# One-hot compares of a segment count: from sixteen 128-wide compares a group to two bulk compares over a 64 by 64 split

## Chip, cores, metric

One core of one Trainium2 chip runs the whole program. The metric is the device time of one execution in microseconds (us). Engines are named as in the profile: PE (TensorE), PEld (its weight loads), DVE (VectorE), ACT (ScalarE), POOL (GpSimd), SP (SyncE, which issues DMAs here).

## What is computed

A graph layer and a mixture-of-experts layer over 3125 nodes of 256 features. The parts that matter here:

```python
h = jax.nn.relu(feat @ W_pool.T + b_pool)
m = h[src] * weight                                   # 53125 edges, sorted by dst
neigh = jax.ops.segment_max(m, dst, num_segments=n)
deg = jax.ops.segment_sum(jnp.ones(...), dst, num_segments=n)
neigh = jnp.where((deg > 0)[:, None], neigh, 0)
return feat @ W_self.T + b_self + (neigh @ W_neigh.T + b_neigh)
```

Then x + that, a layer norm, a top-2 router over 8 experts, and per expert `gelu(x @ W1 + b1) @ W2 + b2`.

## The kernel before

**Stages.** (1) 0 to 60 us: x is normalised, h = relu(xn @ Wp + bp) is computed for 25 tiles of 128 nodes and stored in DRAM (`h_rows`). (2) 60 to 610 us, the edge stage. (3) Some steps that join segments, then 25 tiles of `neigh @ Wn`, the second norm and the router. (4) From about 713 us, 56 tiles of tokens go through the experts.

**The edge stage.** The 53125 edges lie as 128 partitions by 416 columns; a column is one step, 16 steps are a group, there are 26 groups. In each step POOL gathers 128 rows of h by an indirect DMA (L617), ACT multiplies them by the edge weight into `run` (L760), and DVE takes the running maximum with the row before, restarted where the destination changes (L1020). SP stores `run` to DRAM in quarters of a group (L513). In 33 of the 416 columns h is computed in place from x instead (functions `early`), so that POOL has 383 gathers: 16 in group 0, 15 in groups 1 to 17, 14 afterwards.

**Counting.** The degree of each node is counted with one-hots. A destination d is split into d mod 128 and d div 128. DVE makes per step a one-hot of 128 columns, `oh_lo` (L1031), and per group one of 16 by 32, `oh_hi` (L1030), by comparing with an iota in bf16 in SBUF (`iota_b`). At the end of a group PE adds 16 products of the two into a 128 by 32 table in PSUM (L1314). After the last group the table goes to SBUF (L1057, `deg`), two matmuls make prefix sums and totals (L1332, L1333), and DVE turns them into the index of each node's last edge (L1064 to L1073, `end_i`), which the gathers of stage 3 read (L648).

**Beside it.** In the edge stage x @ Ws is computed one tile a group (L1014, L1281 to L1301, L1042), and in groups 0 to 16 the expert weights are loaded and split into two f16 parts (DVE L927 to L968, ACT L728).

**Order.** Every engine has its own program, written out by hand, with semaphores between them. On DVE (function `body`) two groups make one iteration: iteration 0 is written out, iterations 1 to 7 are a hardware loop (with the weight split), iteration 8 is written out, 9 to 11 are a second hardware loop, 12 is written out. The first loop's body has 277 instructions of all kinds, the second's 236. POOL's gather of step s of a group waits until ACT has scaled step s of the group before, and its first gather of a group for the group's indices, which DVE copies in step 1 of the group before (L1025).

Of the kernel before, what the change touches and what calls it, by code (L numbers as in the profile page):

```python
# [24 lines left out]
BF16 = mybir.dt.bfloat16  # L25
# [3 lines left out]
ALU = mybir.AluOpType  # L29
ACT = mybir.ActivationFunctionType  # L30
AX = mybir.AxisListType

P = 128
N, D = 3125, 256
KD = D // P
NT = -(-N // P)
TAIL = N - (NT - 1) * P
E = 53125
COLS = 416
ETAIL = E - (P - 1) * COLS  # L40
G = 16
# [47 lines left out]
def gnn_moe(nc, x, src, dst, ew, Wp, bp, Ws, bs, Wn, bn, Wg, bg, W1, b1, W2, b2, out):  # L89
    ctx = ExitStack()  # L90
    with ctx:
        def sb(name, shape, dt=F32):
            return ctx.enter_context(nc.sbuf_tensor(name, shape, dt))
# [20 lines left out]
        at = [B1_AT]  # L114
# [17 lines left out]

        gath = carve([G, D])
        run = carve([2, G, D])
        iota_b = carve([P], BF16)
        oh_lo = carve([G, P], BF16)
        oh_hi = carve([G, 32], BF16)
        src_i = carve([COLS + G], I32)
        dst_i = carve([COLS], I32)
        lo_f = carve([COLS])  # L140
        hi_f = carve([COLS], BF16)
        w_e = carve([COLS])
        flag = carve([COLS])
# [107 lines left out]
        mean, var = mean_var[:, :, 0], mean_var[:, :, 1]  # L251
        rstd = sb("rstd", [P, NT + 1])
        tmp = sb("tmp", [P, NT + 1])
        deg = sb("deg", [P, NT])
        dmask = sb("dmask", [P, NT])
        dcum = sb("dcum", [P, NT])
        end_f = sb("end_f", [P, NT])
# [14 lines left out]
        queue = sb("queue", [P, 4, MOE_TILES])  # L272
        bnd = sb("bnd", [P, 4, NEXP])
        q_tok = sb("q_tok", [P, MOE_TILES], I32)
        zrow = sb("zrow", [P, 32])
        tab_e = sb("tab_e", [1, MOE_TILES + RING])
        pack_f = sb("pack_f", [1, TURNS])
        packs = sb("packs", [1, TURNS], I32)
# [7 lines left out]
        s_st = sem("statistics_taken")  # L286
        s_x = sems("x_loaded", 5)
        s_wp, s_ld = sem("pool_weights_loaded"), sem("small_inputs_loaded")
        CONSTANTS = 7
        s_srcz = sem("source_pads_set")  # L290
        s_edge, s_src = sem("edges_loaded"), sem("source_indices_loaded")
        s_early, s_kept = sems("early_columns_gathered", PRE_RING), sem("early_columns_stored")
# [53 lines left out]
        def col(t, n):  # L346

            return t[:, bass.ds(n, 1)]
# [26 lines left out]
        s_wsk = sem("inverse_kept")  # L375
        PIECE = WCH // PIECES

        INDEX_AT, MAX_AT, HIGH_AT, BASE_AT = 1, 7, 8, 11
        PARTS = 4
        STEPS = G // PARTS  # L380
        WLINKS = 4
# [2 lines left out]

        w1_p = arena[:, W1_AT:B1_AT].bitcast(F16).rearrange("p (e a k) -> p e a k", e=NEXP, a=2)
        run_v = run_dram[0:P * COLS].rearrange("(p t) d -> p t d", t=COLS)
        IOTA_H = iota_b[:, 0:32].unsqueeze(1).to_broadcast([P, G, 32])

        s_ng, s_zero = sems("neigh_gathered", NG), sem("zero_row_stored")
        s_ntp, s_nT, s_end = sem("neigh_transposed"), sem("neighT_ready"), sem("end_indices_ready")  # L390
# [71 lines left out]
        with nc.Block() as block:  # L462
            @block.sync
            def _(sp):
# [35 lines left out]
                def body(it, weights):  # L500
                    for k in range(2):
# [12 lines left out]
                                         run[:, k, part * STEPS:(part + 1) * STEPS, :]).then_inc(s_rst[k], 16)  # L514
                        if weights in (BOTH, REST) and k == 0 and it is not FIRST:
                            store_w2(it)
                sp.dma_start(run_dram[P * COLS:P * COLS + 1, :].rearrange("a (p c) -> (a p) c", c=32),
                             zrow[0:D // 32, :]).then_inc(s_zero, 16)
                load_weights(0, 0)
                keep_early(*ends[NT])  # L520
                sp.wait_ge(s_kept, 16 * len(PRE_STORES))
# [36 lines left out]
            def _(pool):  # L558
# [16 lines left out]
                pool.memset(tri_lt[:, :], 1.0).then_inc(s_memc, 1)  # L575
                pool.memset(tri_le[:, :], 1.0).then_inc(s_memc, 1)
                pool.memset(valid[:, :], 1.0).then_inc(s_memc, 1)
                pool.wait_ge(s_memc, 5)
                pool.affine_select(out=tri_lt[:, :], in_=tri_lt[:, :], compare_op=ALU.is_gt, fill=0.0,
                                   base=0, pattern=[[1, P]], channel_multiplier=-1).then_inc(s_const, 1)  # L580
                pool.affine_select(out=tri_le[:, :], in_=tri_le[:, :], compare_op=ALU.is_ge, fill=0.0,
# [227 lines left out]
            def _(dve):  # L809
# [46 lines left out]
                for n in range(NT):  # L856
# [22 lines left out]
                dve.sem_inc(s_fold, G - 1)  # L879
                dve.memset(run[:, 1, G - 1, :], 0.0).then_inc(s_fold, 1)  # L880
                link(dve.tensor_copy(dst_f[:, :], dst_i[:, :]))
                link(dve.tensor_copy(iota_b[:, :], iota_r[:, :]))

                dve.wait_ge(s_ld, 16 * 8)
                link(dve.tensor_reduce(b1_row[:, :], b1_n[:, :], AX.X, ALU.max, apply_absolute_value=True))
                dve.tensor_scalar(b1_diag[:, :], ident[0:NEXP * KH, 0:NEXP * KH], b1_row[:, 0:1], None, ALU.mult)\
                   .then_inc(s_bd, 1)
                link(dve.tensor_scalar(part_i[:, :], dst_i[:, :], P - 1, None, ALU.bitwise_and))
                link(dve.tensor_copy(lo_f[:, :], part_i[:, :]))
                link(dve.tensor_scalar(part_i[:, :], dst_i[:, :], 7, None, ALU.arith_shift_right))  # L890
                link(dve.tensor_copy(hi_f[:, :], part_i[:, :]))
                link(dve.memset(flag[:, 0:1], NEG))
                link(dve.tensor_tensor(flag[:, 1:COLS], dst_f[:, 1:COLS], dst_f[:, 0:COLS - 1], ALU.not_equal))
# [115 lines left out]
                def body(it, weights):  # L1009
                    for k in range(2):  # L1010
                        g = it * 2 + k
                        at, slots = pre_of(it, k, weights)

                        dve.tensor_scalar(xn[:, 0, :], x_tile(g), col(mean, g), col(rstd, g),  # L1014
                                          ALU.subtract, ALU.mult).then_inc(s_bxn, 1)
                        for s in range(G):
                            dve.wait_ge(s_scaled, g * G + s + 1 + G)
                            dve.wait_ge(s_fold, g * G + s + G)
                            before = run[:, k, s - 1, :] if s else run[:, 1 - k, G - 1, :]
                            dve.scalar_tensor_tensor(out=run[:, k, s, :], in0=before,  # L1020
                                                     scalar=col(flag, g * G + s), in1=run[:, k, s, :],
                                                     op0=ALU.add, op1=ALU.max).then_inc(s_fold, 1)
                            if s == INDEX_AT:

                                dve.tensor_copy(idxg[:, 1 - k, :], src_i[:, bass.ds(g * G + G, G)])\  # L1025
                                   .then_inc(s_idx, 1)
                            if s == 0:
                                dve.wait_ge(s_cnt, g)
                                hi = hi_f[:, bass.ds(g * G, G)].unsqueeze(2).to_broadcast([P, G, 32])
                                dve.tensor_tensor(oh_hi, hi, IOTA_H, ALU.is_equal)  # L1030
                            last = dve.tensor_scalar(oh_lo[:, s, :], iota_b[:, :], col(lo_f, g * G + s), None,  # L1031
                                                     ALU.is_equal)
                            if s == G - 1:
                                last.then_inc(s_oh, 1)
                            early(at, slots, g, s)
                            if weights == BOTH:
                                this_chunk(it, k, s)
                            if chunk_in_work(it, k, weights):
                                chunk_before(it - 1 + k, 1 - k, s)
                            if s == BASE_AT:  # L1040
                                dve.wait_ge(s_by, g + 1)
                                dve.tensor_tensor(x_tile(g), x_tile(g), ps[:, 4, 0:D], ALU.add)\  # L1042
                                   .then_inc(s_bx, 1)
# [10 lines left out]
                dve.engine_nop().then_inc(s_cs, 1)  # L1054

                dve.wait_ge(s_dgr, 1)
                link(dve.tensor_copy(deg[:, :], ps[:, 2, 0:NT]))  # L1057
                dve.engine_nop().then_inc(s_dg, 1)
                link(dve.tensor_scalar(dmask[:, :], deg[:, :], 0.0, None, ALU.is_gt))
                dve.wait_ge(s_ct, 2)  # L1060
                dve.wait_ge(s_v, 16)
                dve.tensor_tensor(vfix[:, :], vrow[:, :], ps[:, 1, 0:D], ALU.max).then_inc(s_cr, 1)
                dve.wait_ge(s_dsum, 1)
                link(dve.tensor_copy(tmp[:, 0:NT], ps[:, 3, 64:64 + NT]))  # L1064
                link(dve.memset(end_f[:, :], 0.0))
                link(dve.tensor_tensor_scan(dcum[:, :], tmp[:, 0:NT], end_f[:, :], 0.0, ALU.add, ALU.add))
# [154 lines left out]
            def _(pe):  # L1221
# [35 lines left out]
                for i in range(2):  # L1257
# [9 lines left out]
                pe.matmul(ps[:, 1, 0:2 * P], ones[:, :], firstlast.rearrange("p a b -> p (a b)"),  # L1267
                          start=True, stop=True).then_inc(s_flp, 1)
                pe.wait_ge(s_cb, 1)
                pe.matmul(ps[:, 2, 0:32], oh_lo[:, 0, :], oh_hi[:, 0, :], start=True, stop=False)\  # L1270
                  .then_inc(s_cb, 1)

                def spread(e, k):
# [16 lines left out]
                def body(it, weights):  # L1290
                    for k in range(2):
                        g = it * 2 + k
                        pe.wait_ge(s_bxn, g + 1)
                        for c in range(KD):
                            last = pe.transpose(ps[:, 6, c * P:(c + 1) * P], xn[:, 0, c * P:(c + 1) * P],
                                                ident[:, :])
                        last.then_inc(s_btp, 1)
                        pe.wait_ge(s_bxT, g + 1)
                        for c in range(KD):
                            pe.matmul(ps[:, 4, 0:D], xT[:, 0, c, :], wsT[:, c, :], start=(c == 0), stop=False)  # L1300
                        pe.matmul(ps[:, 4, 0:D], ones[0:1, :], bsn_b[0:1, 0, :], start=False, stop=True)\  # L1301
                          .then_inc(s_by, 1)
                        if chunk_in_work(it, k, weights):
                            spread(it - 1 + k, 1 - k)
                        at, slots = pre_of(it, k, weights)
                        for j in range(len(slots)):
                            early(at + j)
                        if weights == BOTH:
                            pe.wait_ge(s_wmx, g + 1)
                            pe.matmul(ps[0:1, 5, 0:P], wm[:, k:k + 1], ident[:, :], start=True, stop=True)\  # L1310
                              .then_inc(s_wmt, 1)
                        pe.wait_ge(s_oh, g + 1)
                        for s in range(G):
                            last = pe.matmul(ps[:, 2, 0:32], oh_lo[:, s, :], oh_hi[:, s, :],  # L1314
                                             start=False, stop=False)
                        last.then_inc(s_cnt, 1)
                pe.wait_ge(s_wT, 3)
# [12 lines left out]
                pe.matmul(ps[:, 2, 0:32], ones[:, :], zrow[:, :], start=False, stop=True).then_inc(s_dgr, 1)  # L1330
                pe.wait_ge(s_dg, 3)
                pe.matmul(ps[:, 3, 0:NT], tri_le[:, :], deg[:, :], start=True, stop=True)  # L1332
                pe.matmul(ps[:, 3, 64:64 + NT], ones[:, :], deg[:, :], start=True, stop=True).then_inc(s_dsum, 1)  # L1333

                def turn(n):
                    pe.wait_ge(s_ng[n % NG], 16 * (n // NG + 1))
# [307 lines left out]
```

## Time and profile before

| | us |
|---|---|
| median of 3 runs (lowest, highest) | 1091.74 (1090.23, 1095.61) |
| the profiled execution | 1091.55 |
| its span, first to last instruction | 1089.8 |
| busy in the span: PE, DVE, ACT, POOL | 714.1, 714.3, 485.7, 635.3 |
| mean granted TensorE clock | 0.714 of full |

The profiled execution takes 1.75 us more than its span, for what lies around the program, and lies 0.2 us under the median. Times in the trace are counted from the first instruction.

### The profile page before, as it was taken

The numbers are of one execution on the slowest core, as the hardware profiler recorded it, in microseconds if no ns is written. First come the engines' busy times: TensorE is split into PE (matmuls) and PEld (weight loads), VectorE is DVE, ScalarE is ACT, GpSimd is POOL, SyncE is SP. The second block draws the span as 40 slices with busy tenths as digits, with TensorE's granted clock in tenths as the row PEclk, the third lists the DMA queues.
The fourth block names the chain that finished last, engine by engine and source line by source line (L and its number), as shares of the span: only waits on it lengthen the run. The fifth ranks groups of instructions, "written<-read, shape, count | busy, mean of one in ns | idle before, by whom it ended". The sixth has DMA issues, their size and how long they took to land. (4 is left out here: it accounts for less than half of the span.)

```text
span 1089.8 us, 19275 instructions
## 1 busy us (share of the span) xinstructions
PE 714.1 (66%) x4059; PEld 469.5 (43%) x4060; DVE 714.3 (66%) x2014; ACT 485.7 (45%) x1030; POOL 635.3 (58%) x583
## 2 busy tenths in 40 slices
PE   4933434343443335566666288169999999999995
PEld 2621212221221213333333166037777777777773
DVE  3776849696686968876767477945555555555553
ACT  2534434453453435454545144225555454554552
POOL 6767777776776767777777442224344344344342
PEclk9965555555555555555555599579999999999998
DMA  8877787786877768766766376732222222222210
GB/s 252 286 238 240 225 290 223 280 282 202 307 236 257 275 208 306 267 223 214 235 220 214 116 252 198 278 141 42 35 35 42 41 37 44 44 39 44 38 15 1
DMA packets 80161, 188.68 MB, mean 173 GB/s; under 512 B 14283, under 2 KB 44962, under 8 KB 77790
## 3 DMA queue, kind: packets, MB, share of 16 engines
q1 hardware_dynamic: 45772, 114.00, 29.3%
q0 software_dynamic: 32272, 71.54, 25.5%
q10 hardware_dynamic: 2050, 2.49, 0.7%
q14 instruction: 54, 0.44, 0.1%
q8 instruction: 13, 0.21, 0.1%
HBM read 105.30 MB, written 84.57 MB: 174 GB/s over the span
## 5 line engine op out<-in xcount | busy, mean ns | idle before, releaser
L617 POOL DMA_INDIRECT arena<-h_rows,arena x383 | 412.5, 1077 | 139.1 <-issue 83.3
L1020 DVE SCALAR_TENSOR_TENSOR arena<-arena 128x256 f32<-128x256 f32 x416 | 198.6, 477 | 127.8 <-ACT arena L760 92.3
L760 ACT ACTIVATE arena<-arena 128x256 f32<-128x256 f32 x416 | 189.7, 499 | 125.6 <-DMA arena<-h_rows,arena 124.0
L1436 POOL DMA_INDIRECT xs<-ffn_in,q_tok x56 | 58.5, 1045 | 188.3 <-ACT xs L1519 187.1
L1613 PE MATMUL ps<-arena,xs 128*128 x1344 | 156.1, 273 | 2.2 <-DVE xs L1551 2.2
L1589 PE MATMUL ps<-arena,xs 128*128 x672 | 155.6, 382 | 0.9 <-DVE xs L1532 0.9
L1613 PEld LDWEIGHTS ps<-arena,xs 128*128 128x128 f16 x1344 | 130.1, 98 | 31.9 <-issue 7.3
L1551 DVE SCALAR_TENSOR_TENSOR xs<-ps,sh,xs 128x512 f16<-128x512 f32 x112 | 78.9, 746 | 86.8 <-ACT xs L1512 86.8
L1503 ACT ACTIVATE xs<-xs 128x512 f32<-128x512 f32 x112 | 70.6, 630 | 101.5 <-DVE xs L1542 100.0
L1031 DVE TENSOR_SCALAR arena<-arena 128x128 bf16<-128x128 bf16 x416 | 111.4, 268 | 0.0
L1443 POOL DMA_INDIRECT out_dram<-xs,q_tok x56 | 88.6, 1583 | 32.9 <-ACT xs L1519 17.0
L1589 PEld LDWEIGHTS ps<-arena,xs 128*128 128x128 f16 x672 | 66.1, 98 | 69.0 <-issue 2.9
L1286 PE MATMUL ps<-arena 128*128 128x256 f32 x132 | 68.5, 674 | 20.1 <-ACT arena L744 20.1
L1542 DVE SCALAR_TENSOR_TENSOR xs<-ps,k,arena 128x512 f32<-128x512 f32 x112 | 78.5, 741 | 3.6 <-PE ps L1589 3.5
L1557 DVE SCALAR_TENSOR_TENSOR xs<-ps,k,arena 128x256 f32<-128x256 f32 x56 | 27.1, 484 | 71.3 <-PE ps L1613 71.3
L1512 ACT ACTIVATE xs<-ps,sh 128x512 f16<-128x512 f32 x112 | 70.1, 675 | 2.2 <-issue 2.2
L1300 PE MATMUL ps<-arena 128*128 128x256 f32 x104 | 53.9, 674 | 18.1 <-ACT arena L764 18.1
L1519 ACT ACTIVATE xs<-xs 128x256 f32<-128x256 f32 x56 | 28.4, 508 | 77.3 <-DVE xs L1557 77.3
L1281 PE MATMUL ps<-ident,arena 128*128 128x128 f32 x66 | 22.7, 448 | 61.1 <-DVE arena L1006 61.1
L1314 PE MATMUL ps<-arena 128*128 128x32 bf16 x416 | 15.8, 189 | 66.1 <-DVE arena L1031 66.1
L1599 PE MATMUL ps<-ident,xs 128*128 128x128 f32 x448 | 58.3, 273 | 1.0 <-ACT xs L1503 1.0
L1286 PEld LDWEIGHTS ps<-arena 128*128 128x128 f32 x132 | 38.8, 324 | 39.2 <-ACT arena L744 33.3
(250 smaller groups left out, 1055.0 us busy)
## 6 DMA issues: line engine op xcount, KB each, us to landing
running_max<-arena SPq DMA_DIRECT2D x104, 512.0 KB
arena<-in_L_ffn_W_dram SPq DMA_DIRECT2D x16, 1024.0 KB, 6.7
w_parts<-arena SPq DMA_DIRECT2D x8, 1024.0 KB, 10.4
arena<-h_rows,arena POOLq DMA_INDIRECT x383, 3.8
arena<-w_parts SPq DMA_DIRECT2D x5, 1024.0 KB, 7.3
arena<-in_L_ffn_b_dram SPq DMA_DIRECT2D x1, 4096.0 KB, 15.5
early_columns<-arena SPq DMA_DIRECT2D x4, 896.0 KB, 5.0
ffn_in<-arena SPq DMA_DIRECT2D x1, 3300.0 KB, 11.7
```

What stands on the lines that cost most here:

```text
L617: pool.indirect_dma_start(gath[:, s, :], None, h_dram, bass.IndirectOffsetOnAxis(index, 0), bounds_check=last_h, oob_is_err=False)\
L760: act.activation(run[:, k, s, :], gath[:, s, :], ACT.Copy, scale=col(w_e, g * G + s)).then_inc(s_scaled, 1)
L1020: dve.scalar_tensor_tensor(out=run[:, k, s, :], in0=before, scalar=col(flag, g * G + s), in1=run[:, k, s, :], op0=ALU.add, op1=ALU.max).th ...
L1031: last = dve.tensor_scalar(oh_lo[:, s, :], iota_b[:, :], col(lo_f, g * G + s), None, ALU.is_equal)
L1286: pe.matmul(ps[:, 1, 0:D], xT[:, 1, c, :], wpT[:, c, :], start=(c == 0), stop=False)
L1443: pool.indirect_dma_start(out, bass.IndirectOffsetOnAxis(q_tok[:, n:n + 1], 0), yw[:, n % 2, :], None, bounds_check=last_tok, oob_is_err=F ...
L1503: act.activation(hid[:, half * 512:(half + 1) * 512], pre[:, half * 512:(half + 1) * 512], ACT.Gelu).then_inc(s_gel, 1)
L1512: act.activation(hidT[:, 0, half * HALF:half * HALF + HALF, :].rearrange("p c t -> p (c t)"), ps[:, GP + half, :], ACT.Copy, scale=col(sh, ...
L1542: dve.scalar_tensor_tensor(out=pre[:, half * 512:(half + 1) * 512], in0=ps[:, HP + half, :], scalar=col(k1, e), in1=b, op0=ALU.mult, op1=A ...
L1551: dve.scalar_tensor_tensor(out=part[1], in0=ps[:, GP + half, :], scalar=col(sh, e), in1=part[0], op0=ALU.mult, op1=ALU.subtract).then_inc( ...
L1589: last = pe.matmul(ps[:, HP + half, :], tgT[:, q, a, c, :], w.rearrange("p a h -> p (a h)"), start=(c + a + b == 0), stop=(c == KD - 1 and ...
L1613: last = pe.matmul(ps[:, YP + u % 2, 0:D], hidT[:, a, c, :], w.rearrange("p a d -> p (a d)"), start=(c + a + b == 0), stop=(c == KH - 1 an ...
```

## The change

Destinations are split into d mod 64 and d div 64, so that both one-hots are 64 wide and the table of counts is 64 by 64. Both one-hots of a group are made by one compare each over 16 by 64 elements, in steps 3 and 5, against an iota of f32 that stands in PSUM. POOL makes two more constants. After the last group the table is brought back to nodes of 128 by 25 with six small matmuls in place of two, and the mask of nodes without edges is taken from PSUM after them.

```diff
-        oh_lo = carve([G, P], BF16)
-        oh_hi = carve([G, 32], BF16)
+        oh_lo = carve([G, HALF_P], BF16)
+        oh_hi = carve([G, HALF_P], BF16)
...
-        IOTA_H = iota_b[:, 0:32].unsqueeze(1).to_broadcast([P, G, 32])
+        CELLS = [P, G, HALF_P]
+        IOTA_H = ps[:, 3, IOTA_AT:IOTA_AT + HALF_P].unsqueeze(1).to_broadcast(CELLS)
...
+                pool.memset(tri_up[:, :], 1.0).then_inc(s_memc, 1)
+                pool.memset(ident_up[:, :], 0.0).then_inc(s_memc, 1)
...
+                pool.affine_select(out=ident_up[:, :], in_=ident_up[:, :], compare_op=ALU.not_equal, fill=1.0,
+                                   base=HALF_P, pattern=[[-1, P]], channel_multiplier=1).then_inc(s_const, 1)
+                pool.affine_select(out=tri_up[:, :], in_=tri_up[:, :], compare_op=ALU.is_ge, fill=0.0,
+                                   base=-HALF_P, pattern=[[1, P]], channel_multiplier=-1).then_inc(s_const, 1)
...
-                link(dve.tensor_copy(iota_b[:, :], iota_r[:, :]))
+                link(dve.tensor_copy(ps[:, 3, IOTA_AT:IOTA_AT + HALF_P], iota_r[:, 0:HALF_P]))
...
-                            if s == 0:
+                            if s == CELLS_AT:
                                 dve.wait_ge(s_cnt, g)
-                                hi = hi_f[:, bass.ds(g * G, G)].unsqueeze(2).to_broadcast([P, G, 32])
+                                hi = hi_f[:, bass.ds(g * G, G)].unsqueeze(2).to_broadcast(CELLS)
                                 dve.tensor_tensor(oh_hi, hi, IOTA_H, ALU.is_equal)
-                            last = dve.tensor_scalar(oh_lo[:, s, :], iota_b[:, :], col(lo_f, g * G + s), None,
-                                                     ALU.is_equal)
-                            if s == G - 1:
-                                last.then_inc(s_oh, 1)
+                            if s == CELLS_AT + 2:
+                                lo = lo_f[:, bass.ds(g * G, G)].unsqueeze(2).to_broadcast(CELLS)
+                                dve.tensor_tensor(oh_lo, lo, IOTA_H, ALU.is_equal).then_inc(s_oh, 1)
...
-                link(dve.tensor_copy(deg[:, :], ps[:, 2, 0:NT]))
+                link(dve.tensor_copy(deg[0:HALF_P, :], ps[0:HALF_P, 2, 0:HALF_P]))
...
-                link(dve.tensor_scalar(dmask[:, :], deg[:, :], 0.0, None, ALU.is_gt))
...
-                dve.wait_ge(s_dsum, 1)
+                dve.wait_ge(s_dsum, 3)
+                link(dve.tensor_scalar(dmask[:, :], ps[:, 3, 128:128 + NT], 0.0, None, ALU.is_gt))
...
-                            last = pe.matmul(ps[:, 2, 0:32], oh_lo[:, s, :], oh_hi[:, s, :],
+                            last = pe.matmul(ps[0:HALF_P, 2, 0:HALF_P], oh_lo[:, s, :], oh_hi[:, s, :],
...
-                pe.matmul(ps[:, 3, 0:NT], tri_le[:, :], deg[:, :], start=True, stop=True)
-                pe.matmul(ps[:, 3, 64:64 + NT], ones[:, :], deg[:, :], start=True, stop=True).then_inc(s_dsum, 1)
+                low, up = deg[0:HALF_P, 0:2 * NT:2], deg[0:HALF_P, 1:2 * NT:2]
+                for at, a, b in ((128, ident[0:HALF_P, :], ident_up[0:HALF_P, :]),
+                                 (64, ones[0:HALF_P, :], ones[0:HALF_P, :]),
+                                 (0, tri_le[0:HALF_P, :], tri_up[0:HALF_P, :])):
+                    pe.matmul(ps[:, 3, at:at + NT], a, low, start=True, stop=False)
+                    pe.matmul(ps[:, 3, at:at + NT], b, up, start=False, stop=True).then_inc(s_dsum, 1)
```

## Rows read from the trace of the kernel before

**Rows 1.** Windows view, iteration 7: window, length, busy (count) per engine, clock, DMA share, GB/s.
```profile
383.30:425.60 42.30, 18.82 (x72) 10.17 (x72) 34.17 (x113) 19.61 (x42) 30.27 (x29) 0.50 0.77 266
```
**Rows 2.** POOL's gathers: groups of lines, 60:610 then 425:606; then durations, min/median/max ns.
```profile
L617 POOL DMA_INDIRECT arena<-h_rows,arena x383 | 412.5, 1077 | 139.1 <-issue 83.3 <-ACT arena L760 31.1 <-DVE arena L1025 18.0
...
L617 POOL DMA_INDIRECT arena<-h_rows,arena x133 | 140.7, 1058 | 40.5 <-issue 29.0 <-ACT arena L760 11.6
...
L617 POOL DMA_INDIRECT arena<-h_rows,arena x383: 994/998/2076, 60.8 to 604.7; - x192
```
**Rows 3.** Waits view, POOL: who waited for whom, us in total, times, longest.
```profile
POOL arena L617 <- DVE arena L1025: 18.0, 7, 4.8
```
**Rows 4.** Waits view, DVE, 60:610; then DVE's scan in one group (407.17:425.56).
```profile
DVE arena L1020 <- issue: 33.4, 6, 6.0
DVE arena L1014 <- issue: 14.6, 8, 3.1
...
L1020 DVE SCALAR_TENSOR_TENSOR arena<-arena 128x256 f32<-128x256 f32 x16 | 7.6, 474 | 1.4 <-ACT arena L760 1.3
```
**Rows 5.** Timeline where iteration 7 begins: start us, us long, idle before it, its releaser.
```profile
383.32 0.41 DVE L1014 TENSOR_SCALAR arena<-xs,mean_var,rstd 128x256 f32 x1 [3.07 <-issue]
389.11 0.48 DVE L1020 SCALAR_TENSOR_TENSOR arena<-arena 128x256 f32<-128x256 f32 x1 [5.38 <-issue]
...
391.76 1.04 POOL L617 DMA_INDIRECT arena<-h_rows,arena  x1 [3.80 <-DVE arena L1025]
```
**Rows 6.** Timeline where iteration 11, in the second loop, begins.
```profile
535.19 0.41 DVE L1014 TENSOR_SCALAR arena<-xs,mean_var,rstd 128x256 f32 x1 [0.27 <-issue]
```
**Rows 7.** DMA view, 378:426, GB/s in 40 slices and instruction queue; then 499:592, all queues.
```profile
GB/s 377 89 147 75 338 294 365 406 297 164 17 0 17 280 328 195 396 202 106 92 91 366 314 143 99 178 188 289 275 405 454 403 423 406 403 427 336 405 314 212
...
q14 instruction: 6, 0.05, 0.3%
...
q0 software_dynamic: 3303, 9.01, 34.8%
q1 hardware_dynamic: 3456, 11.54, 33.6%
```
**Rows 8.** Timeline, DVE: the old one-hots and what starts after them.
```profile
402.42 0.24 DVE L1031 TENSOR_SCALAR arena<-arena 128x128 bf16<-128x128 bf16 x1
402.58 0.74 DVE L968 SCALAR_TENSOR_TENSOR arena<-arena,wsc 128x512 f16<-128x512 f32 x1
...
407.89 0.67 DVE L1030 TENSOR_TENSOR arena<-arena 128x512 bf16<-128x512 bf16 x1
408.49 0.25 DVE L1031 TENSOR_SCALAR arena<-arena 128x128 bf16<-128x128 bf16 x1
```
**Rows 9.** Timeline: slow gathers with the DVE instructions beside them.
```profile
407.66 1.86 POOL L617 DMA_INDIRECT arena<-h_rows,arena  x1 [0.30 <-issue]
409.83 1.26 POOL L617 DMA_INDIRECT arena<-h_rows,arena  x1 [0.31 <-ACT arena L760]
410.14 0.23 DVE L1031 TENSOR_SCALAR arena<-arena 128x128 bf16<-128x128 bf16 x1
...
603.17 1.25 POOL L617 DMA_INDIRECT arena<-h_rows,arena  x1 [0.30 <-issue]
603.46 0.25 DVE L1031 TENSOR_SCALAR arena<-arena 128x128 bf16<-128x128 bf16 x1
603.62 0.42 DVE L1042 TENSOR_TENSOR xs<-xs,ps 128x256 f32<-128x256 f32 x1
```
**Rows 10.** Timeline after the last group: the sums of degrees and their index.
```profile
613.83 0.62 PE L1332 MATMUL ps<-deg,tri_le 128*128 128x25 f32 x2 [0.33 <-DVEq L1058]
...
617.84 0.18 DVE L1073 CAST end_i<-end_f 128x25 int32<-128x25 f32 x1
...
619.48 1.03 POOL L648 DMA_INDIRECT arena<-running_max,end_i  x1 [2.33 <-DMA running_max<-arena]
```
**Rows 11.** Timeline, POOL: its first gather, after it made the constants.
```profile
7.78 1.21 POOL L602 DMA_INDIRECT arena<-in_x_dram,arena  x1 [3.79 <-DMA arena<-in_src_dram]
```

More of the change, by code:

```diff
@@ L33 @@
 P = 128
+HALF_P = 64
+IOTA_AT = 256
 N, D = 3125, 256
@@ L134, in gnn_moe @@
         run = carve([2, G, D])
-        iota_b = carve([P], BF16)
-        oh_lo = carve([G, P], BF16)
-        oh_hi = carve([G, 32], BF16)
+        oh_lo = carve([G, HALF_P], BF16)
+        oh_hi = carve([G, HALF_P], BF16)
         src_i = carve([COLS + G], I32)
         dst_i = carve([COLS], I32)
-        lo_f = carve([COLS])
+        lo_f = carve([COLS], BF16)
+        tri_up = carve([P])
+        ident_up = carve([P])
         hi_f = carve([COLS], BF16)
@@ L253, in gnn_moe @@
         tmp = sb("tmp", [P, NT + 1])
-        deg = sb("deg", [P, NT])
+        deg = sb("deg", [P, HALF_P])
         dmask = sb("dmask", [P, NT])
@@ L274, in gnn_moe @@
         q_tok = sb("q_tok", [P, MOE_TILES], I32)
-        zrow = sb("zrow", [P, 32])
+        zrow = sb("zrow", [P, HALF_P])
         tab_e = sb("tab_e", [1, MOE_TILES + RING])
@@ L288, in gnn_moe @@
         s_wp, s_ld = sem("pool_weights_loaded"), sem("small_inputs_loaded")
-        CONSTANTS = 7
+        CONSTANTS = 9
         s_srcz = sem("source_pads_set")
@@ L376, in gnn_moe @@
         PIECE = WCH // PIECES
-        INDEX_AT, MAX_AT, HIGH_AT, BASE_AT = 1, 7, 8, 11
+        INDEX_AT, MAX_AT, HIGH_AT, BASE_AT, CELLS_AT = 1, 7, 8, 11, 3
         PARTS = 4
@@ L516, in body @@
                             store_w2(it)
-                sp.dma_start(run_dram[P * COLS:P * COLS + 1, :].rearrange("a (p c) -> (a p) c", c=32),
-                             zrow[0:D // 32, :]).then_inc(s_zero, 16)
+                sp.dma_start(run_dram[P * COLS:P * COLS + 1, :].rearrange("a (p c) -> (a p) c", c=HALF_P),
+                             zrow[0:D // HALF_P, :]).then_inc(s_zero, 16)
                 load_weights(0, 0)
@@ L577, in _ @@
                 pool.memset(valid[:, :], 1.0).then_inc(s_memc, 1)
-                pool.wait_ge(s_memc, 5)
+                pool.memset(tri_up[:, :], 1.0).then_inc(s_memc, 1)
+                pool.memset(ident_up[:, :], 0.0).then_inc(s_memc, 1)
+                pool.wait_ge(s_memc, 7)
+                pool.affine_select(out=ident_up[:, :], in_=ident_up[:, :], compare_op=ALU.not_equal, fill=1.0,
+                                   base=HALF_P, pattern=[[-1, P]], channel_multiplier=1).then_inc(s_const, 1)
+                pool.affine_select(out=tri_up[:, :], in_=tri_up[:, :], compare_op=ALU.is_ge, fill=0.0,
+                                   base=-HALF_P, pattern=[[1, P]], channel_multiplier=-1).then_inc(s_const, 1)
                 pool.affine_select(out=tri_lt[:, :], in_=tri_lt[:, :], compare_op=ALU.is_gt, fill=0.0,
@@ L887, in _ @@
                    .then_inc(s_bd, 1)
-                link(dve.tensor_scalar(part_i[:, :], dst_i[:, :], P - 1, None, ALU.bitwise_and))
+                link(dve.tensor_scalar(part_i[:, :], dst_i[:, :], HALF_P - 1, None, ALU.bitwise_and))
                 link(dve.tensor_copy(lo_f[:, :], part_i[:, :]))
-                link(dve.tensor_scalar(part_i[:, :], dst_i[:, :], 7, None, ALU.arith_shift_right))
+                link(dve.tensor_scalar(part_i[:, :], dst_i[:, :], 6, None, ALU.arith_shift_right))
                 link(dve.tensor_copy(hi_f[:, :], part_i[:, :]))
@@ L1269, in _ @@
                 pe.wait_ge(s_cb, 1)
-                pe.matmul(ps[:, 2, 0:32], oh_lo[:, 0, :], oh_hi[:, 0, :], start=True, stop=False)\
+                pe.matmul(ps[0:HALF_P, 2, 0:HALF_P], oh_lo[:, 0, :], oh_hi[:, 0, :], start=True, stop=False)\
                   .then_inc(s_cb, 1)
@@ L1329, in _ @@
                 pe.wait_ge(s_bx, GROUPS)
-                pe.matmul(ps[:, 2, 0:32], ones[:, :], zrow[:, :], start=False, stop=True).then_inc(s_dgr, 1)
+                pe.matmul(ps[0:HALF_P, 2, 0:HALF_P], ones[:, 0:HALF_P], zrow[:, :], start=False, stop=True).then_inc(s_dgr, 1)
                 pe.wait_ge(s_dg, 3)
-                pe.matmul(ps[:, 3, 0:NT], tri_le[:, :], deg[:, :], start=True, stop=True)
-                pe.matmul(ps[:, 3, 64:64 + NT], ones[:, :], deg[:, :], start=True, stop=True).then_inc(s_dsum, 1)
+                low, up = deg[0:HALF_P, 0:2 * NT:2], deg[0:HALF_P, 1:2 * NT:2]
[4 more added lines that the diff above has]
+                    pe.matmul(ps[:, 3, at:at + NT], b, up, start=False, stop=True).then_inc(s_dsum, 1)
                 def turn(n):
```

## The prediction

> **What bounds the kernel now.** The two ends of the run are not touched by this change in any way that counts, so I read the page's slices first only to find the stage: the edge stage, 60 to 605 us, half of the span. The chain that ended last only covers the experts after it, so within the stage I read lines and waits by engine.
>
> POOL comes first. Its 383 gathers run from 60.8 to 604.7 us: 412.5 us busy and 139.1 us idle, of which 6.6 us lie before the first [rows 2]. So the stage is POOL's chain: 412.5 + 132.5 = 545.0 us. A gather takes 0.998 us at the median and 0.30 us pass to the next where nothing holds it [rows 2, 9]; 383 of them at that pitch would take about 498 us. The other 47 us are two things. (a) Gathers that take longer than the median: 412.5 - 383 x 0.998 = 30.3 us. (b) Waits for the next group's indices, L1025 on DVE: 18.0 us in 7 waits, less the usual 0.30 each, 15.9 us [rows 3].
>
> **Why POOL waits for DVE (b).** An iteration of the first loop is 113 DVE instructions and 34.2 us busy [rows 1]. Its 30 gathers need 30 x 1.30 = 39 us, so DVE should keep up. But where an iteration begins DVE stands still twice, with no engine named: 3.07 us before L1014 and 5.38 us before the first L1020; POOL then waits 3.80 us for L1025 [rows 5]. Over the stage these are 33.4 us in 6 waits and 14.6 us in 8, about 8.0 us for each of the 6 times that the loop jumps back [rows 4]. With the some 1.4 us a group in which L1020 waits for ACT [rows 4], an iteration is 34.2 + 8.0 + 2.8 = 45.0 us, more than POOL's 39 plus its slow gathers. In the second loop the same jump costs 0.27 us [rows 6]. What tells the loops apart is the instruction queue: 6 packets, 0.05 MB, thus 8 KB or 128 instructions each, between 378 and 426 us, and from 499 to 592 us, with two passes of the second loop in it, no instruction queue at all [rows 7]. So I read the stalls as DVE fetching its code again. The body of 277 instructions begins 3 instructions before a block of 128 ends (the 3 that run between the two stalls, L1014 the last of them), so it lies in four blocks; the second's 236 lie in three, and are kept. The Trainium skill, page "Runtime: NRT & Kernel Launch", section "Instruction fetch mechanics", states 32 KiB of instruction memory in blocks of 16 KiB, and a stall for a taken branch that leaves the window; the trace agrees with the stall, while its packets are 8 KB.
>
> **Why gathers are slow (a).** The slow ones end about 0.7 us after a one-hot L1031 ends: 409.83 + 1.26 = 411.09, L1031 ended at 410.37; 407.66 + 1.86 = 409.52, L1031 ended at 408.74; 603.17 + 1.25 = 604.42, L1031 ended at 603.71, though an L1042, with one input in PSUM, follows L1031 directly [rows 8, 9]. The pattern repeats through the stage. So L1031 and the making of descriptors on POOL exclude each other, and L1042 does not hold POOL. The Trainium skill, page "SBUF — State Buffer", on the port pair that VectorE and GpSimd share, says the same of single-source VectorE instructions in a two-port mode; by it the new compares, with two sources and one in PSUM, leave POOL alone.
>
> **The change, part by part.**
> 1. *Loop body.* 32 L1031 go, 64 instructions of 277; two bulk compares come with a register instruction each. Body about 217. Ahead of the loop iteration 0 loses 32 and gains 2, so the loop begins 30 instructions earlier, 33 before the block's end: 33 + 128 + 56, three blocks. Like the second loop it should be kept; the 6 x 8.0 us of DVE's stalls go. Taken: gone; bounds: nothing to all 8.0 us each.
> 2. *DVE's work.* An L1031 costs 0.16 us (402.42 to 402.58), an L1030 0.60 us for 512 elements (407.89 to 408.49) [rows 8]: 32 x 0.16 + 2 x 0.60 = 6.3 us an iteration. The new compares have 1024 elements: twice 0.60 less the fixed part, about 1.13 us, four an iteration, 4.5 us. The source in PSUM adds nothing I can see: L1042 has 256 elements in 0.42 us, on the line of L1030's 512 in 0.67. Bounds: 1.13 to 2.3 us each. Net -1.8 us; the iteration becomes 34.2 - 1.8 + 2.8 = 35.2 us against POOL's 39, so DVE is no longer late, and (b) goes: **-15.9 us**. Up to 2.1 us a compare it would still hold.
> A rule speaks against PSUM here: the Trainium skill, page "VectorE: DVE Perf Modes", section "The perf-mode tier table", gives a bf16 tensor_tensor in SBUF 2x and any PSUM operand 1x; with its formula (N + 151)/0.96 a compare would be 1.22 us long in PSUM and 0.69 us in SBUF, an estimate, 2.1 us an iteration given away. But L1030, all bf16 in SBUF with a broadcast operand, shows 0.67 us for 512 elements: that is 1x already.
> 3. *POOL's slow gathers.* Without L1031 I take 25 of the 30.3 us away, **-25 us**; the rest may come with other DVE work. Bounds: 0 to 30.3.
> 4. *After the last group.* The two f32 products take about 1.05 us; six take 3.2 us from 613.83, to 617.0; the mask and the chain to `end_i` (0.22 + 2.3 us) then end at 619.6, where L648 now starts at 619.48 on the landing of another DMA [rows 10]: **+0.3 us** (0 to 1).
> 5. *Costs hidden.* POOL's 4 more constants, under 1 us, lie in the 3.79 us before its first gather [rows 11]. The one-hots' signal comes in step 5 and not 15, so PE, which counts at the end of a group, waits less; its queue has room (18.8 us busy of 42.3 [rows 1]). L1031's wait is nobody's; the wait for PE's count moves from step 0 to 3, later, behind it L1020 of step 4, but PE is done long before. Two blocks of 1.1 us delay the scan, covered by POOL's 4 us of slack an iteration. SP's queue gets no new DMA.
>
> Sum: 1091.55 (the profiled execution) - 15.9 - 25 + 0.3 = 1051.0 us. Against the median, 0.2 us higher, the difference is nothing. What is late next is POOL's own pitch; DVE follows with 4 us to spare.
>
> **Rivals.**
> - *Fetches stay* (the body is still not kept, or the fetch ahead drives its first block out; by the skill's two blocks of 256, the body lies in two of them, but a third fetched ahead would replace the first). An iteration of DVE is then 43.2 us in place of 45.0: 7 x 1.8 = 12.6 us, and of the slow gathers only those of the last groups count, 140.7 - 133 x 0.998 = 8 us, of which 7 go: 1072 us. For it: I rely on one loop as a witness. Against it: two jumps of that loop without a fetch.
> - *Gathers stay slow* with the stalls gone: POOL collides as often with other DVE work (L968, L1020). 1091.55 - 15.9 = 1076 us. For it: the 1.86 us gather is also held through L1030 and L1020. Against: its end follows L1031.
> - *Transfers or weight loads limit*: 30 gathers in 39 us raise an iteration's rate from 266 to some 290 GB/s [rows 1], and L927 needs weights that land close to its turn. Slices above 400 GB/s [rows 7] speak against. With 1.4 us lost an iteration, 1061 us.
> - *Slower*: the bulk compares themselves shut POOL out. Each lasts 1.2 us and stands behind an L1020 of 0.4 us; a gather wants its turn every 1.3 us, so one meets each of these 1.6 us, on average 0.65 us after their start, and waits 0.95 us: 52 x 0.95 = 49 us, 1100 us. It is slower than now where the delay passes (15.9 + 25)/52 = 0.79 us a compare. L1042 in rows 9 speaks against.
> - *Nothing*: stalls and collisions are both replaced by others of the same size (the split does what it says for DVE, yet POOL is held elsewhere): 1090 us.
>
> **How the numbers follow.** A measurement of this kernel tells about 0.5% (5 us) from no change. Forecast, 0.60: 1051, own range 1045 to 1058 (slow gathers 20 to 30 us, tail 0 to 1). Fetches stay 0.13; slow gathers stay 0.12; transfers 0.07; slower 0.04; nothing 0.04. The range reaches up to the fetch rival with 3 us for its bounds to 1075, and leaves out the rivals at 1076, 1090 and 1100, 0.20 together; down to 1043, if all 30.3 us and a little in the first groups go. Faster 0.92, same 0.04, slower 0.04.
>
> **What the changed profile would show.** Right: L1020 and L1014 wait for "issue" no more than tenths; no instruction packets in passes 2 to 7; no wait of L617 for L1025; L617 near 1.01 us mean, last start near 563 us; the new compares 1.2 us long; L648's first start within 1 us of the landing it waits for. Wrong: idle gaps of 3 and 5 us on DVE every second group (fetches stay), a mean of L617 near 1.07 us (slow gathers stay), compares of over 2 us, or gathers that end right behind them.

## The result, and the profile after

The changed kernel takes **1083.19 us** (median of 4 runs, 1081.09 to 1084.26), the kernel before 1093.67 us beside it (1090.23 to 1097.79): ratio **0.991, 95% interval 0.988 to 0.994**. It is faster by 10.5 us, where the forecast had 41, and outside the range of 1043 to 1075 us.

POOL's gathers in the view that groups instructions by line, then in that of one tile (durations min/median/max, first and last start), then POOL's wait for the indices (us, times, longest):

```profile
L627 POOL DMA_INDIRECT arena<-h_rows,arena x383 | 419.1, 1094 | 124.2 <-issue 81.4 <-ACT arena L770 34.2 <-DMA h_rows<-arena 7.8
```

```profile
L627 POOL DMA_INDIRECT arena<-h_rows,arena x383: 994/998/2332, 62.0 to 596.6; - x192
```

```profile
POOL arena L627 <- DVE arena L1035: 0.9, 3, 0.3
```

DVE's scan and the two new compares in groups, and DVE's wait for "issue":

```profile
L1030 DVE SCALAR_TENSOR_TENSOR arena<-arena 128x256 f32<-128x256 f32 x416 | 199.4, 479 | 156.6 <-ACT arena L770 147.4 <-DVE arena L1030 6.4
...
L1040 DVE TENSOR_TENSOR arena<-arena,ps 128x1024 bf16<-128x1024 f32 (+1 forms) x26 | 31.6, 1214 | 0.0
L1043 DVE TENSOR_TENSOR arena<-arena,ps 128x1024 bf16<-128x1024 f32 (+1 forms) x26 | 31.5, 1212 | 0.0
```

```profile
DVE arena L1024 <- issue: 0.4, 2, 0.2
```

L627 is L617 of before, L1030 is L1020 (the running maximum, called the scan below), L1024 is L1014, L1035 is L1025. Against [rows 2 to 4]: the stalls of 33.4 and 14.6 us are gone, the waits for the next indices fell from 18.0 to 0.9 us, and the new compares take 1.21 us. But the gathers are not shorter; their sum rose from 412.5 to 419.1 us, and the longest from 2.08 to 2.33.

The difference of the two spans, 1089.8 - 1082.5 = 7.3 us, closes like this: POOL's idle time between its first and last gather is 15.9 us less, its gathers 6.6 us more, the first one starts 1.2 us later (62.0 against 60.8), and what follows the last start takes 485.9 us in place of 485.1, 0.8 more: 15.9 - 6.6 - 1.2 - 0.8 = 7.3.

Two slow gathers in the timeline of after, where a scan is the only long instruction of DVE nearby:

```profile
485.43 0.48 DVE L1030 SCALAR_TENSOR_TENSOR arena<-arena 128x256 f32<-128x256 f32 x1 [0.21 <-ACT arena L770]
485.53 1.25 POOL L627 DMA_INDIRECT arena<-h_rows,arena  x1 [0.30 <-ACT arena L770]
...
486.86 0.48 DVE L1030 SCALAR_TENSOR_TENSOR arena<-arena 128x256 f32<-128x256 f32 x1 [0.94 <-ACT arena L770]
487.09 1.12 POOL L627 DMA_INDIRECT arena<-h_rows,arena  x1 [0.30 <-issue]
```

The scans end at 485.91 and 487.34, the gathers at 486.78 and 488.21: each 0.87 us after the scan. Now [rows 9] read differently. The gather at 409.83 ended at 411.09; 0.87 us before that is 410.22, and L1031, which started at 410.14, was still running. In before 364 of the 416 L1031 follow an L1020 directly; they start some 0.08 us before it is over and end some 0.17 us after it, so that "0.7 us after L1031" and "0.87 us after L1020" fit the same gathers. The change took L1031 away, and the gathers kept to the scan. A compare is different:

```profile
474.27 1.21 DVE L1040 TENSOR_TENSOR arena<-arena,ps 128x1024 bf16<-128x1024 f32 x1
474.91 1.00 POOL L627 DMA_INDIRECT arena<-h_rows,arena  x1 [0.30 <-issue]
475.67 0.48 DVE L1030 SCALAR_TENSOR_TENSOR arena<-arena 128x256 f32<-128x256 f32 x1 [0.19 <-ACT arena L770]
```

A gather that starts inside it, with 0.57 us of it still to go, takes 1.00 us.

So the theory for the experiments (it proved too narrow, see the constant row below): a gather that starts while a DVE instruction with **two inputs in SBUF** runs is held until it ends (the scan; also L978, 0.74 us). A DVE instruction that reads PSUM for one of them holds nothing. The rivals: the small one-hots (the prediction's), any DVE instruction, the bulk compares. The second question is whether the 15.9 us came from the place of the loop's code, as forecast, or from the work that DVE was spared.

### The profile page after: what moved, and what is told of

The parts are those of the page before. It is cut to its first block and busy times, and to the rows that moved or that the text cites. A ratio compares the mean times of both kernels' runs of the same rounds, so it can differ in the third digit from the quotient of the medians.

```text
span 1082.5 us, 18606 instructions
## 1 busy us (share of the span) xinstructions
PE 727.8 (67%) x4067; PEld 485.1 (45%) x4068; DVE 690.0 (64%) x1624; ACT 488.1 (45%) x1030; POOL 642.9 (59%) x587
## 3 DMA queue, kind: packets, MB, share of 16 engines
q1 hardware_dynamic: 45764, 114.00, 29.8%
## 5 line engine op out<-in xcount | busy, mean ns | idle before, releaser
L627 POOL DMA_INDIRECT arena<-h_rows,arena x383 | 419.1, 1094 | 124.2 <-issue 81.4
L1030 DVE SCALAR_TENSOR_TENSOR arena<-arena 128x256 f32<-128x256 f32 x416 | 199.4, 479 | 156.6 <-ACT arena L770 147.4
L770 ACT ACTIVATE arena<-arena 128x256 f32<-128x256 f32 x416 | 192.3, 500 | 205.2 <-DMA arena<-h_rows,arena 203.1
L1290 PEld LDWEIGHTS ps<-ident,arena 128*128 128x128 f32 x66 | 9.5, 203 | 127.9 <-DVE arena L1016 102.9
L1532 ACT ACTIVATE xs<-xs 128x256 f32<-128x256 f32 x56 | 28.4, 508 | 77.3 <-DVE xs L1570 77.3
L1612 PEld LDWEIGHTS ps<-ident,xs 128*128 128x128 f32 x448 | 51.1, 142 | 2.3 <-ACT xs L1516 1.5
```

Of the source, the lines that this page charges most:

```text
L627: pool.indirect_dma_start(gath[:, s, :], None, h_dram, bass.IndirectOffsetOnAxis(index, 0), bounds_check=last_h, oob_is_err=False)\
L770: act.activation(run[:, k, s, :], gath[:, s, :], ACT.Copy, scale=col(w_e, g * G + s)).then_inc(s_scaled, 1)
L1030: dve.scalar_tensor_tensor(out=run[:, k, s, :], in0=before, scalar=col(flag, g * G + s), in1=run[:, k, s, :], op0=ALU.add, op1=ALU.max).th ...
L1612: last = pe.transpose(ps[:, GP + half, c * P:(c + 1) * P], hid[:, at * P:(at + 1) * P], ident[:, :])
```

## The experiments

Times beside before's own in the same set: 1092.71 us (19 runs) for the first three, 1091.39 (13) for the next three, 1093.22 (14) for the three after. "Slow sum" is the gathers' busy time less 383 x 0.998 us, as in the prediction; it was 30.3 us before and 36.9 after.

**Where the loop's code begins.** Empty instructions ahead of DVE's first loop, nothing else in the kernel before; here three, in a second kernel two:

```diff
+                for _ in range(3):
+                    dve.engine_nop()
                 groups(dve, body)
```

> The kernel before with three empty instructions of DVE ahead of its first loop, and nothing else: by my count the body's 277 instructions then begin with a block of 128 and lie in three, not four. Fetch theory: DVE's stalls at the loop's jumps go (before: 33.4 us in 6 waits and 14.6 us in 8; here under 2 us each), POOL's waits for L1025's indices with them (18.0 us to under 3), and the time is 1075 to 1084 us, about what the whole change gave (1083.2). Rival (the stalls come from the amount of DVE work that the change takes away, or from the data that lands): the stalls stay and the time is that of the kernel before, 1090 to 1095 us.

> The same with two empty instructions, so that the body begins one instruction before a block ends and lies in four blocks still. Fetch theory: the stalls stay (about 8 us for each of 6 jumps), 1089 to 1096 us, no change from before. Rival (any shift of the loop helps, or a wait ahead of it that the empty instructions change): as the kernel with three, 1075 to 1084 us.

Measured: **1083.88 us** with three (ratio 0.991, 0.987 to 0.994), **1094.04 us** with two (1.001, 0.999 to 1.003). DVE's waits for "issue" with three:

```profile
DVE arena L1014 <- issue: 0.8, 2, 0.5
```

and with two:

```profile
DVE arena L1014 <- issue: 49.9, 8, 9.1
```

The packets of the instruction queue that serves DVE, over the whole run, with three:

```profile
q14 instruction: 24, 0.20, 0.1%
```

and with two:

```profile
q14 instruction: 54, 0.44, 0.1%
```

One empty instruction decides over 10 us. With two, by the prediction's count, the body begins one instruction before a block of 128 ends, and the two stalls of [rows 5] fall together in one of up to 9.1 us. With three it begins with a block and lies in three, and the kernel before, with all its one-hots, is as fast as the changed one. So the place of the loop's code alone gives what the change gave; that DVE is spared work (from 60 to 605 us it is busy 402.3 us in before, 383.4 in after) is worth nothing that these runs show. The changed kernel with its loop in four blocks was not run.

**The small one-hots.** 15 of the 16 L1031 of a group left out (my text below says 14 of the 15), with three empty instructions; the low one-hots of those columns are zero, the degrees not counted. The body is shorter and begins earlier, and DVE's loop does not stall either: L1014 waits 0.3 us in all for "issue".

```diff
-                            last = dve.tensor_scalar(oh_lo[:, s, :], ...)
                             if s == G - 1:
-                                last.then_inc(s_oh, 1)
+                                dve.tensor_scalar(oh_lo[:, s, :], ...).then_inc(s_oh, 1)
```

> The kernel with three empty instructions, and without 14 of the 15 small one-hots L1031 of each group (the low one-hots of those columns stay zero, so the degrees are not counted). Theory of the prediction (L1031 makes gathers slow): POOL's gather falls from 1.07 to at most 1.02 us mean, 20 to 25 us less, 1052 to 1060 us. Theory that I hold now (the running-maximum instruction L1020, two inputs in SBUF, holds a gather that starts while it runs): the mean stays at 1.06 to 1.09 us and the time at 1074 to 1084 us, within 4 us of the kernel with three empty instructions alone.

```profile
L617 POOL DMA_INDIRECT arena<-h_rows,arena x383 | 425.4, 1111 | 123.1 <-issue 86.3 <-ACT arena L760 29.9 <-DMA h_rows<-arena 6.6
```

Measured: 1090.48 us (0.997, 0.995 to 0.999), mean gather 1.111 us, above the 1.06 to 1.09 that I gave. Without the small one-hots the gathers are no shorter; the prediction's reason falls. The trace of before says why: 14 gathers that start 0.08 to 0.10 us into an L1031, with nothing else running on DVE, do end 0.87 us after it, but the instruction is over after 0.25 us, so they take 1.02 to 1.04 us and no more. The time is 6.6 us above the kernel with three empty instructions, more than the 4 that I allowed. The two spans differ by 6.1 us, of which 3.3 are a later last gather (601.3 us against 598.0), nearly all in longer gathers (425.4 against 421.3 us), and 2.8 us lie after it. Wrong degrees give the later stages other data; that this is the cause is not shown. Why the scans and gathers meet more often without the one-hots was not settled.

**The scan with one input in PSUM.** In the kernel after, the row before is replaced by a constant row of the same shape in a bank that only DVE touches (the running maximum is left out):

```diff
-                            before = run[:, k, s - 1, :] if s else run[:, 1 - k, G - 1, :]
+                            before = ps[:, 3, 0:D]
```

> The kernel after, with the running maximum's first input read from a constant row in PSUM instead of the row before in SBUF; the maximum over a segment is left out, the count, shapes and order of the instructions stay. Theory (an instruction of DVE with two SBUF inputs holds a gather that starts beside it): the gather's mean falls from 1.094 to 1.00 to 1.03 us, POOL's busy time from 419 to about 390 us, and the time to 1045 to 1060 us. Rival (gathers collide with any DVE instruction, or with transfers that land, whatever its operands): the mean stays at 1.07 to 1.10 us and the time at 1080 to 1086 us.

```profile
L627 POOL DMA_INDIRECT arena<-h_rows,arena x383 | 389.4, 1017 | 122.7 <-issue 87.2 <-ACT arena L770 27.1 <-DMA h_rows<-arena 6.2
...
L1031 DVE SCALAR_TENSOR_TENSOR arena<-ps,arena 128x256 f32<-128x256 f32 x416 | 198.6, 477 | 130.0 <-ACT arena L770 116.8 <-DVE arena L1031 10.0 <-issue 0.4
```

Measured: **1053.43 us** (0.965, 0.962 to 0.969). The scan (L1031 in this kernel) takes the same 0.477 us, as often; of DVE's work in this stage only this input has changed, its place and what it holds. The scan's wait for ACT fell with the stage, from 147.4 to 116.8 us, and the slow sum fell from 36.9 to 7.1 us. Sorted by which DVE instruction is in flight as a gather starts (the one that started last, up to 0.02 us after the gather counted in): 132 gathers that start in a scan take 0.997 us on average here; in after 123 such take 1.129 us. In both, what starts with L978's two-input instruction (L979 here) is still long (1.25 us over 20 gathers here, 1.71 over 25 in after).

What is left of the slow sum here shows that two inputs in SBUF are not the only case. L1017 scales an f32 tile in SBUF, one tensor as input:

```profile
474.76 0.40 DVE L1017 TENSOR_SCALAR arena<-arena 128x256 f32<-128x256 f32 x1
474.97 1.06 POOL L627 DMA_INDIRECT arena<-h_rows,arena  x1 [0.31 <-ACT arena L770]
475.08 0.48 DVE L1031 SCALAR_TENSOR_TENSOR arena<-ps,arena 128x256 f32<-128x256 f32 x1
```

474.76 + 0.40 = 475.16 and 474.97 + 1.06 = 476.03, again 0.87 us later; the scan that follows reads PSUM and adds nothing. Over all the traces, 55 gathers start 0.125 to 0.25 us into such an f32 scaling (L1014 and L1006 of before and their like) with nothing else running on DVE; 49 of them are held. None is held in 393 that start in the f32 reductions of the weight split (L927 and its like) with 0.18 us or more of them to go, or in 52 in BATCH_NORM_STATS2.

**The compares.** Left out of the kernel after (one-hots zero, degrees not counted), and, in another kernel, kept with the iota in SBUF:

```diff
-        IOTA_H = ps[:, 3, IOTA_AT:IOTA_AT + HALF_P].unsqueeze(1).to_broadcast(CELLS)
+        IOTA_H = iota_b[:, :].unsqueeze(1).to_broadcast(CELLS)
```

> The kernel after without both bulk compares (one-hots zero, so the degrees are not counted); DVE has 63 us less to do. Theory (the scan instruction is what holds the gathers, and DVE is off the path): the gather's mean stays at 1.07 to 1.10 us, the time within 5 us of the kernel after, 1078 to 1085 us. Rival (the bulk compares hold gathers, 52 of them by 0.5 us or more): the mean falls by 0.07 us or more and the time to 1055 us or less.

> The kernel after with the iota in SBUF as bf16, so that the bulk compares have both inputs in SBUF. Theory (two SBUF inputs hold a gather that starts beside them, to 0.87 us after their end): each of the 52 compares holds one gather by about 0.9 us on average, POOL's busy time rises by 30 to 50 us where it isn't hidden, and the time is 1105 to 1130 us. Rival (where the iota stands doesn't matter to POOL): 1080 to 1087 us. Rival (the compare becomes twice as fast in SBUF): the compare takes 0.7 us in place of 1.21.

Without them: 1087.02 us, mean gather 1.090 us, the last gather at 595.1 us against 596.6, and 4.4 us more after it, again on other data, which is not shown to be the cause. The median is 2 us above the range that I gave. The gathers' busy time is 417.5 us against 419.1: to POOL the compares cost no more than a profile scatters. With the iota in SBUF: **1116.22 us** (1.022, 1.019 to 1.025), slow sum 70.3 us, while a compare takes the same 1.22 us:

```profile
478.75 1.22 DVE L1041 TENSOR_TENSOR arena<-arena 128x1024 bf16<-128x1024 bf16 x1
479.31 1.53 POOL L628 DMA_INDIRECT arena<-h_rows,arena  x1 [0.30 <-issue]
```

478.75 + 1.22 = 479.97; 479.31 + 1.53 = 480.84, 0.87 us later. The 49 gathers that start in such a compare take 1.60 us on average; the 47 in after, with the iota in PSUM, 0.999. So the forecast's rival "bulk compares shut POOL out" describes a kernel that is one operand away, and its cost of 49 us was too high by half: the kernel takes 33 us more than the changed one (the forecast put 52 meetings of 0.95 us, there were 49 of 0.6). It also gives the change's iota in PSUM its worth.

**A version that keeps the maximum.** ACT writes the scaled rows into two banks of PSUM in turn, from which the scan takes them; two small uses of PE move to other banks, and DVE, not ACT, now waits until `run` has been stored:

```diff
-                            act.activation(run[:, k, s, :], gath[:, s, :], ACT.Copy,
+                            act.wait_ge(s_fold, g * G + s + G - 1)
+                            act.activation(ps[:, 6 + s % 2, 0:D], gath[:, s, :], ACT.Copy,
...
-                                                     scalar=col(flag, g * G + s), in1=run[:, k, s, :],
+                                                     scalar=col(flag, g * G + s), in1=ps[:, 6 + s % 2, 0:D],
```

> The kernel after, whole, with the scaled rows written by ACT to two banks of PSUM in turn, so that the running maximum reads one input from SBUF and one from PSUM; the banks come free as two small uses of PE move into other banks, and ACT may be two rows ahead of DVE instead of fifteen. Theory (two SBUF inputs hold a gather): the gather's mean falls to 1.00 to 1.03 us and the time to 1045 to 1060 us, near the 1053.4 us of the kernel with the constant row, with the maximum kept. Rival (ACT, now at most two rows ahead, makes DVE late and DVE makes POOL wait for indices): the mean falls, but POOL's wait for L1035's indices rises above 15 us and the time is 1065 to 1080 us.

> The kernel before with the same rows in PSUM and with DVE's first loop beginning at a block (three empty instructions), so with the small one-hots L1031 and the compare L1030 of before. Theory: the 416 small one-hots, one SBUF input each, hold no gather, the 26 compares L1030 some; the mean of the gather is 1.01 to 1.04 us and the time 1048 to 1064 us, within 6 us of the changed kernel with the same rows. Rival (the small one-hots, and the 3 us that they add to DVE's iteration, matter once the scan does not hold POOL): over 1066 us.

> The same with two empty instructions: the loop of 278 begins one instruction before a block ends and lies in four. Theory: DVE's stalls stay, about 8 us for each of 6 jumps, its iteration is some 43 to 45 us against POOL's 38 to 39, so the gathers' gain is mostly given back as POOL's wait for indices (L1025, 25 us or more), and the time is 1075 to 1090 us. Rival (the two gains add): 1058 to 1070 us.

Measured: 1057.05 us (0.966, 0.964 to 0.969), 1055.48 us (0.966, 0.962 to 0.970), 1085.70 us (0.993, 0.991 to 0.996). **Two versions compute all of it and beat both kernels, by 26 and 28 us the changed one.** They don't differ by more than their runs scatter, so the small one-hots cost nothing that shows here either. POOL's longest waits for a free row, in the kernel with the loop at a block, and then one instruction short:

```profile
POOL arena L620 <- ACT ps L762: 28.9, 95, 0.3
```

```profile
POOL arena L620 <- ACT ps L762: 69.4, 117, 7.1
```

My text named the wait for L1025 here; it is for ACT, which may be only two rows ahead of the stalled DVE. The two effects don't add. In medians:

| running maximum | loop at a block | one instruction short | difference |
|---|---|---|---|
| row in SBUF (kernel before) | 1083.9 us | 1094.0 us | 10.2 us |
| row in PSUM | 1055.5 us | 1085.7 us | 30.2 us |
| difference | 28.4 us | 8.3 us | |

**Both kernels once more**, one profile each:

> The kernel before, profiled once more, to see how far the slow gathers' sum scatters by itself (30.3 us in the first profile: 412.5 us busy less 383 gathers of 0.998). If the 6.6 us by which that sum rose with the change come from the change, it is 28 to 33 us again, at a span of 1089 to 1092 us. If they are scatter, it lies anywhere from 30 to 40 us, as in the shifted variant of this kernel (36.8 us), and the span moves with it.

> The kernel after, profiled once more: 35 to 39 us of slow gathers if the rise belongs to the change, 30 to 42 us if it is scatter. POOL's idle time within the gathers is the same as in the first profile to within 3 us, 124 us, in both cases, and the span 1079 to 1086 us.

```profile
L617 POOL DMA_INDIRECT arena<-h_rows,arena x383 | 408.4, 1066 | 143.8 <-issue 82.6 <-ACT arena L760 32.0 <-DVE arena L1025 23.1
```

Before: span 1091.8 us, idle 143.8 us, slow sum 26.2. After: span 1079.6 us, idle 122.5, slow sum 35.0. The slow sum of before fell below the range I gave for either reading. It is lower than after's in both pairs, by 6.6 and 8.8 us, with some 4 us of scatter; but the kernel before has 36.8 us with two empty instructions and 39.1 with three, so the rise needs none of the change's own instructions. It comes and goes with how the gathers fall among the scans. Idle time and slow sum together are steadier than each: 169.4 and 170.0 us in before, 171.4 with two empty instructions; 161.1 and 157.5 in after, 161.7 with three. In the kernels with stalls the one takes the place of the other.

## Why the prediction was wrong

By its own steps:

1. *Loop body.* Right as far as the runs show: the body that was to lie in three blocks is kept, with 22 packets of the instruction queue in place of 54 and no stall at a jump. The Trainium skill, page "Runtime: NRT & Kernel Launch", section "Instruction fetch mechanics", has the engine keep a window of two blocks of 256 instructions and stall on a taken branch that leaves it; the trace agrees with a stall for a target that isn't held, and the step of one instruction between the second and the first experiment fits blocks of 128 and a loop that is kept in three of them and not in four.
2. *DVE's work.* The compare was put at 1.13 us and measured 1.21; POOL's idle time fell by the 15.9 us forecast, to the tenth by chance (143.8 - 122.5 = 21.3 in the second pair). The choice to leave PSUM's price at nothing was right: 1.22 us with the iota in SBUF.
3. ***POOL's slow gathers* is the step that failed**: -25 us, measured +6.6. Its reason, "L1031 and the making of descriptors on POOL exclude each other", named the wrong one of two instructions that nearly always come together: what holds the gathers is mostly the scan, which the change leaves in place. An L1031 of 0.25 us can hold a gather for some 0.04 us at most. The trace of before could have told them apart: the 71 gathers that start in an L1031, 38 of them after L1020's end, have a median of 0.999 us, the 128 that start in an L1020 one of 1.097. The prediction went by what ends before a slow gather ends, and not by what runs as a gather starts, nor by the gathers that are not slow. The Trainium skill, page "SBUF — State Buffer", section "SBUF: two separate sides", says of the port pair that VectorE and GpSimd share that a VectorE instruction with two SBUF inputs takes it too, against GpSimd work that reads SBUF; a gather reads its indices from `arena`, which is in SBUF. The prediction drew on that page for L1031 and for the compares, and left the same rule's verdict on L1020 unread. The runs agree with it: 0.997 against 1.129 us for the gathers that start in a scan, by where one input lies.
4. *After the last group.* +0.3 us forecast, +0.8 measured, within its bounds.
5. *Costs hidden.* The start came 1.2 us later (62.0 against 60.8 us); but the same start lies at 61.0 in the second profile of after and 61.2 in that of before, so no cost is seen there.

The rival *Gathers stay slow* was the right one, at 1076 us, and for its own reason, collisions with L968 and L1020; it had 0.12. Its price was 7 us too low. It took the whole wait off and left the slow sum at 30.3 us, but these were not independent: while DVE's iteration of 45 us is the longer, a slow gather only shortens POOL's wait. The starts of POOL's groups show it. Two groups take 45.3 us in before (301.1 to 346.4 us), with 1.7 us of slow gathers and 4.4 of waiting in them; 43.5 us in after (319.7 to 363.2), 4.4 and none. In the version with rows in PSUM it is 40.4 us (303.8 to 344.2), which is near the 39 that the prediction had for POOL alone. So the two steps of the forecast were each worth little without the other (10.2 and 8.3 us in the table, 38.6 together), and only the first was made by this change.

That a constant row gives 1053.4 us, beside 1051.0 forecast, says that the size of what slow gathers and stalls cost together was read well; how near the two numbers are is in part luck, as 29.8 us of a slow sum of 36.9 went, where the forecast took 25 of 30.3.

## What to carry to other kernels

When an engine's operations are now and then long, sort them all, the normal ones too, by what each other engine is doing as they start, and count; two suspects that always run together can't be told apart by the ends of a few long ones. Where VectorE works beside gathers that POOL issues, count its instructions with both inputs in SBUF and its f32 scalings from SBUF to SBUF, and put one input in PSUM where a bank is free. A short one costs little, as only what is left of it beyond some 0.13 us is waited for. Before spending effort on a loop's work, see whether its code stalls at the jump, and shift it by an empty instruction or two; and where two engines take turns at being late, price both repairs together.

## What was not expected of the hardware

One empty instruction ahead of a loop of 277 is worth 10.2 us (1094.04 to 1083.88 us), and 30.2 us once POOL is not held otherwise. A gather that starts in a two-input SBUF instruction of DVE ends 0.87 us after it, for scans of 0.48 us and compares of 1.22 us alike, where one alone takes 0.998 us; the delay is thus the rest of the instruction less 0.13 us. The first moment is free: with only the scan running on DVE, none of 31 gathers that start in its first 0.05 us is held, and all 595 that start 0.10 to 0.30 us into it are. Where such instructions follow without a gap, a gather can be held through several: the longest of after, 2.33 us from 131.62, outlasts an L978 and an L1024 and ends 0.87 us after the L1030 behind them. The bulk compare takes 1.21 us with its second input in PSUM and 1.22 with all in SBUF as bf16. That L978 and the f32 scalings hold gathers in the same way is only seen in the traces; no run took them away.
